# The norm of the gathered rows by TensorE and ScalarE, pair by pair, with eight row gathers moved one phase on

## What was changed

For each pair, four transposes turn the rows of H into PSUM, ScalarE copies them out, one product with `center` (identity less mean) centres them, ScalarE squares, one product with `mean` averages, ScalarE makes the inverse deviation as exp(-0.5 ln(var + eps)), VectorE does the maximum with zero and the scaling, four transposes turn back, and ScalarE adds 1e-7 into H. Up to pair 20 two pairs overlap; from pair 21 on (`first`) a pair is finished before the next is placed and begun. PRE goes from 2 to 1, so that eight of the 16 own-row gathers go from the sort phase to layer 0. The clearing of used semaphores (`retire`) is called at the start of layer 0/1 as well.

```diff
-            for q, cs in enumerate(groups):
-                norm_act(g, act, act_in, act_out, q + 1, len(cs) * CH, t[q % 2])
-                if q in placed_at:
-                    place(placed_at[q])
+            def flatten(q):
+                act.wait_ge(turned, q + 1)
+                act.copy(xT[:, 0:n], psA[:, 0:n]).then_inc(flat, 1)
+            def squares(q):
+                act.wait_ge(centred, q + 1)
+                act.activation(square[:, 0:n], psC[q % 2][:, 0:n], ACT.Square).then_inc(squared, 1)
+            def invert(q):
+                act.wait_ge(averaged, q + 1)
...
+                act.activation(inverse[:, 0:n], psV[:, 0:n], ACT.Ln, bias=g.eps[:, :]).then_inc(inverted, 1)
+                act.wait_ge(inverted, 2 * q + 1)
+                act.activation(inverse[:, 0:n], inverse[:, 0:n], ACT.Exp, scale=-0.5).then_inc(inverted, 1)
+            def put(q):
+                act.wait_ge(returned, q + 1)
+                act.wait_ge(akept[q % 2], 16 * (q // 2 + 1))
+                act.activation(rows, psB[:, 0:n], ACT.Identity, bias=tiny[:, :]).then_inc(filled, 1)
+            act.preload_act_table_set("natural_log_exp_and_others")
+            for q in range(pairs + 1):
+                if q >= first:
+                    invert(q - 1)
+                    put(q - 1)
+                    if q < pairs:
+                        place(q)
+                if q < pairs:
+                    flatten(q)
+                if 0 < q < first:
+                    invert(q - 1)
+                if q < pairs:
+                    squares(q)
+                if 0 < q < first:
+                    put(q - 1)
...
+            for q in range(pairs + 1):          # TensorE
+                if q >= first:
+                    average(q - 1)
+                    turn_back(q - 1)
+                if q < pairs:
+                    turn(q)
+                if 0 < q < first:
+                    average(q - 1)
+                if q < pairs:
+                    centre(q)
+                if 0 < q < first:
+                    turn_back(q - 1)
...
-            for q in range(len(groups)):
-                centre(q)
+            for q in range(pairs):              # VectorE
+                v.wait_ge(inverted, 2 * (q + 1))
                 if q:
-                    scale(q - 1)
-            scale(len(groups) - 1)
+                    v.wait_ge(returned, q)
+                v.scalar_tensor_tensor(hT[:, 0:n], psC[q % 2][:, 0:n], 0.0, inverse[:, 0:n], ALU.max, ALU.mult).then_inc(scaled, 1)
...
-    g.PRE, g.DELTA = 2, N + CH
+    g.PRE, g.DELTA = 1, N + CH
```

More of the change, by code:

```diff
@@ L630, in order_edges @@
     E, W, N = g.E, g.W, g.N
-    NE, NG = 4, 4
-    groups = [range(i, min(i + NG, g.NCH)) for i in range(0, g.NCH, NG)]
+    NE = 4
     pairs = -(-g.NCH // 2)
@@ L635, in order_edges @@
     NO, turned_back, first = 4, 8, 21
-    placed_at = {1: 21, 4: 22, 7: 23, 9: 24}
     S0 = 112
     FULL, REST = g.FULL, g.REST
-    assert len(groups) == 13
     with Phase(g, "sort") as ph:
         padded, blank, loaded, dgot, made, chain = (ph.sem(n) for n in ("padded", "blank", "loaded", "dgot", "made", "chain"))
-        rgot, paid = ph.sem("rgot"), ph.sem("paid")
+        rgot, paid, filled = ph.sem("rgot"), ph.sem("paid"), ph.sem("ln_filled")
         decoded, kept, back, ends, edged = (ph.sem(n) for n in ("decoded", "kept", "back", "ends", "edged"))
@@ L648, in order_edges @@
         akept = [ph.sem(f"akept{i}") for i in range(2)]
-        act_in, act_out = ph.sem("ln_in"), ph.sem("ln_out")
+        able, turned, flat, centred, squared, averaged, inverted, scaled, returned = (
+            ph.sem("ln_" + n) for n in ("able", "turned", "flat", "centred", "squared", "averaged", "inverted", "scaled", "returned"))
         key = ph.sb("key", [SR, G2, SF], I32)
@@ L658, in order_edges @@
         before, after = ph.sb2("before", [P, 1]), ph.sb2("after", [P, 1])
[L659 to L663, removed]
+        xT, square, inverse, hT = (ph.sb("ln_" + n, [P, 512]) for n in ("xT", "square", "inverse", "hT"))
+        tiny = ph.sb("tiny", [P, 1])
+        psA, psV = ph.ps("ln_psA"), ph.ps("ln_psV")
         space = H[:, :, :].rearrange("p w f -> p (w f)")
@@ L669, in order_edges @@
         join = Join(ph, g, net, space[:, free * 2 * CH * D:])
+        psC, psB = [ph.ps("ln_psC"), join.psR], join.ps
         weights = Weights(ph, g, a)
@@ L681, in of_pair, with flat_rows @@
             return slice(2 * q * CH, min(2 * q + 2, g.NCH) * CH)
-        def of_group(q):
-            return slice(groups[q][0] * CH, (groups[q][-1] + 1) * CH)
+        def flat_rows(q):
+            cols = of_pair(q)
+            return space[:, cols.start * D:cols.stop * D], (cols.stop - cols.start) * D
         @block.sync
@@ L757, in _, with turn, centre, average @@
             weights.tensor(pe)
+            def turn(q):
+                rows, n = flat_rows(q)
+                pe.wait_ge(hcopied, 2 * (q + 1))
+                if q:
+                    pe.wait_ge(flat, q)
+                for i in range(n // P):
+                    ins = pe.transpose(psA[:, i * P:(i + 1) * P], rows[:, i * P:(i + 1) * P], g.ident[:, :])
+                ins.then_inc(turned, 1)
+            def centre(q):
+                n = flat_rows(q)[1]
+                pe.wait_ge(flat, q + 1)
+                if q >= 2:
+                    pe.wait_ge(scaled, q - 1)
+                pe.matmul(psC[q % 2][:, 0:n], g.center[:, :], xT[:, 0:n], start=True, stop=True).then_inc(centred, 1)
+            def average(q):
+                n = flat_rows(q)[1]
+                pe.wait_ge(squared, q + 1)
+                pe.matmul(psV[:, 0:n], g.mean[:, :], square[:, 0:n], start=True, stop=True).then_inc(averaged, 1)
+            def turn_back(q):
+                n = flat_rows(q)[1]
+                pe.wait_ge(scaled, q + 1)
+                if q:
+                    pe.wait_ge(filled, q)
+                for i in range(n // P):
+                    ins = pe.transpose(psB[:, i * P:(i + 1) * P], hT[:, i * P:(i + 1) * P], g.ident[:, :])
+                ins.then_inc(returned, 1)
+            pe.wait_ge(able, 1)
+            for q in range(pairs + 1):
[10 more added lines that the diff above has]
+                    turn_back(q - 1)
         @block.scalar
@@ L797, in _ @@
             act.dma_start(QA[:, :], g.qa_lin.rearrange("(p w) -> p w", w=W)).then_inc(qback, 16)
-            for q, cs in enumerate(groups):
-                norm_act(g, act, act_in, act_out, q + 1, len(cs) * CH, t[q % 2])
-                if q in placed_at:
-                    place(placed_at[q])
+            def flatten(q):
+                n = flat_rows(q)[1]
+                act.wait_ge(turned, q + 1)
+                act.copy(xT[:, 0:n], psA[:, 0:n]).then_inc(flat, 1)
+            def squares(q):
+                n = flat_rows(q)[1]
+                act.wait_ge(centred, q + 1)
+                act.activation(square[:, 0:n], psC[q % 2][:, 0:n], ACT.Square).then_inc(squared, 1)
+            def invert(q):
+                n = flat_rows(q)[1]
+                act.wait_ge(averaged, q + 1)
+                if q:
+                    act.wait_ge(scaled, q)
+                act.activation(inverse[:, 0:n], psV[:, 0:n], ACT.Ln, bias=g.eps[:, :]).then_inc(inverted, 1)
+                act.wait_ge(inverted, 2 * q + 1)
+                act.activation(inverse[:, 0:n], inverse[:, 0:n], ACT.Exp, scale=-0.5).then_inc(inverted, 1)
+            def put(q):
+                rows, n = flat_rows(q)
+                act.wait_ge(returned, q + 1)
[16 more added lines that the diff above has]
+                    put(q - 1)
             act.wait_ge(qback, 16)
+            act.wait_ge(filled, pairs)
         @block.vector
@@ L811, in _ @@
             v.memset(early[:, 0:11 * W], 0.0).then_inc(blank, 1)
-            filled = weights.clear(v)
+            done_clearing = weights.clear(v)
+            link(v.memset(tiny[:, :], 1e-7))
             net.top(v, link)
@@ L861, in _ @@
             v.sem_inc(ranked, 1)
-            weights.finish(v, filled)
+            weights.finish(v, done_clearing)
+            v.sem_inc(able, 1)
             flag_segments(g, v, link, K[1], B, before[1], after[1], edged, 16 * 4)
[L865 to L885, removed]
-            for q in range(len(groups)):
-                centre(q)
+            for q in range(pairs):
+                n = flat_rows(q)[1]
+                v.wait_ge(inverted, 2 * (q + 1))
                 if q:
-                    scale(q - 1)
-            scale(len(groups) - 1)
+                    v.wait_ge(returned, q)
+                v.scalar_tensor_tensor(hT[:, 0:n], psC[q % 2][:, 0:n], 0.0, inverse[:, 0:n], ALU.max, ALU.mult).then_inc(scaled, 1)
 def norm_dve(v, link, act_in, act_out, count, x, n, t, out, between):
@@ L1321, in _ @@
             pool.iota(line[:, 0, :], [[1, SF]], base=0, channel_multiplier=SF).then_inc(numbered, 1)
+            retire(g)
             for c in range(g.NCH):
```

## What the kernel has to compute

```python
h = jnp.maximum(_layernorm(x, axis=-1), 0.0)        # (x - mean) / sqrt(var + 1e-5), per row of 32
x = x + _L0_gnn_ref(h, edge_index, ...)             # edge_msg = relu(h[src]) + 1e-7; softmax per target; MLP
h = jnp.maximum(_layernorm(x, axis=-1), 0.0)
x = x + _L1_gnn_ref(h, ...)
...
```

## The kernel as it stood

| what | number |
|---|---|
| VectorE busy, of the span | 4423.0 us (74%) |
| GpSimd busy, of the span | 4412.4 us (74%) |
| TensorE, ScalarE busy | 2201.3 us (37%), 1588.4 us (27%) |
| 1010 to 1112 us (the norm): VectorE, ScalarE, GpSimd, TensorE busy | 80.76, 6.35, 78.61, 0.00 us |
| 1507 to 1603 us (end of layer 0): TensorE busy, granted clock | 86.87 us, 1.00 |
| 1603 to 1700 us (start of layer 0/1): TensorE busy, granted clock | 22.31 us, 0.50 |
| own-row gathers of layer 0 (376): busy, idle between | 370.7 us, 118.7 us |
| pair gathers within 1009 to 1112 us (53): mean | 1172 ns |

### One profiled run, no edit

One profiled execution on the slowest core, in us unless ns is written; L12 is line 12 of the kernel. 1 busy time (PEld: TensorE's weight loads), 2 busy tenths in 40 slices (PEclk: granted clock), 3 DMA queues, 4 the chain that ended last, 5 costly groups with the idle time before them and its releaser, 6 DMA issues. The chain is left out here.

```text
span 5993.6 us, 39982 instructions
## 1 busy us (share of the span) xinstructions
PE 2201.3 (37%) x7947; PEld 1448.7 (24%) x7947; DVE 4423.0 (74%) x8572; ACT 1588.4 (27%) x2988; POOL 4412.4 (74%) x4331
## 2 busy tenths in 40 slices
PE   0000000000622351003666777533357767775221
PEld 0000000000511120002444566433334334343110
DVE  9999997899488779997998788666756756664110
ACT  0000000222411130112332333355545545553000
POOL 7777777777777747775776777577767767775777
PEclk9999999999855565556887788655579988986555
DMA  2111111111388731234443344477757757784110
GB/s 46 29 31 36 29 27 31 25 26 25 90 121 121 105 76 39 67 91 129 108 111 95 55 63 66 69 100 99 99 76 83 92 74 82 87 85 80 48 48 19
DMA packets 641274, 417.04 MB, mean 70 GB/s; under 512 B 358465, under 2 KB 591764, under 8 KB 640263
## 3 DMA queue, kind: packets, MB, share of 16 engines
q0 software_dynamic: 138736, 87.60, 23.7%
q1 hardware_dynamic: 481724, 292.72, 16.7%
q10 hardware_dynamic: 20570, 34.17, 1.6%
HBM read 229.23 MB, written 187.55 MB: 70 GB/s over the span
## 5 line engine op out<-in xcount | busy, mean ns | idle before, releaser
L1015 POOL DMA_INDIRECT gin_ring<-tab,QB x784 | 792.7, 1011 | 242.9 <-issue 238.1
L1015 POOL DMA_INDIRECT c_ring<-tab,QB x784 | 779.1, 994 | 243.5 <-issue 238.4
L2015 PE MATMUL c_psU<-spline,c_hzT 97*128 97x288 f32 x1568 | 559.0, 506 | 228.5 <-DVE c_V L1970 221.1
L1705 POOL DMA_INDIRECT nodes<-H,a_out x392 | 410.3, 1047 | 162.0 <-issue 119.2
L1015 POOL DMA_INDIRECT sort_ring<-xe_tab,b_place x392 | 424.3, 1082 | 122.7 <-issue 119.2
L1015 POOL DMA_INDIRECT c_ring<-a_tab,b_place x392 | 394.7, 1007 | 154.3 <-issue 105.4
L1015 POOL DMA_INDIRECT sort_ring<-in_x_dram,sort_raw x392 | 416.2, 1062 | 119.9 <-issue 119.2
L1015 POOL DMA_INDIRECT l_ring<-agg_tab,QA x392 | 406.1, 1036 | 119.3 <-issue 119.3
L2938 POOL DMA_INDIRECT out_dram<-out_rowr,b_out x392 | 387.8, 989 | 140.9 <-issue 119.2
L1015 POOL DMA_INDIRECT l_ring<-in_x_dram,a_own x376 | 370.7, 986 | 118.7 <-issue 114.3
L2015 PEld LDWEIGHTS c_psU<-spline,c_hzT 97*128 97x128 f32 x1568 | 345.2, 235 | 361.3 <-issue 196.9
(11 more groups left out here) (607 smaller groups left out, 7759.9 us busy)
## 6 DMA issues: line engine op xcount, KB each, us to landing
a_tab<-l_rows SPq DMA_DIRECT2D x49, 468.0 KB, 3.1
tab<-c_rows SPq DMA_DIRECT2D x147, 128.0 KB, 2.1
x_lin<-c_ring SPq DMA_DIRECT2D x49, 256.0 KB, 3.2
c_din<-dst_lin SPq DMA_DIRECT2D x98, 128.0 KB, 2.9
c_ring<-tab SPq DMA_DIRECT2D x98, 128.0 KB, 3.1
c_ring<-tab,QB POOLq DMA_INDIRECT x784, 3.5
dst_lin<-c_yd SPq DMA_DIRECT2D x98, 128.0 KB, 3.2
c_xin<-x_lin SPq DMA_DIRECT2D x98, 128.0 KB, 4.6
```

Of the source, the lines that this page charges most:

```text
L1015: pool.indirect_dma_start(out=ring[:, at + j, :], out_offset=None, in_=table, in_offset=bass.IndirectOffsetOnAxis(ap=idx[:, w:w + 1], axis ...
L1705: pool.indirect_dma_start(out=g.nodes2, out_offset=bass.IndirectOffsetOnAxis(ap=A.out[:, w:w + 1], axis=0), in_=Z[:, w, :], in_offset=None ...
L2015: ins = pe.matmul(self.psU[i % 2][:, t, 0:288], self.hzT[c % 2][:, (2 * i + t) * P:(2 * i + t + 1) * P], w[:, :, :].rearrange("p o j -> p ...
```

## Expected

The prediction took the new norm chain to end the sort phase and GpSimd's gathers to end layer 0: 27 us later start plus 10 us longer layer 0, 37 us slower, 6019 us, range 5996 to 6052.

## Timing with the edit

Run time went up by 0.66%.

The changed kernel takes 6023.05 us (median of 4 runs, 6019.29 to 6028.11) against 5981.22 us before: ratio 1.0066, 95% interval 1.0054 to 1.0079, some 42 us slower. The profiled executions took 6025.4 and 5995.4 us, 30 us apart; the one of before lies 14 us above its median, so their spans understate the difference. At the start of layer 0/1 the two traces are 41.6 us apart.

What follows compares the result with a forecast made beforehand.

Steps and rivals of the forecast that it cites:

- GpSimd ends the sort phase and layer 0 before the change: Kernel before: GpSimd's last own-row gather at 1109 us ends the norm stage; its last at 1598.5 us ends layer 0.
- 81 us of VectorE work removed buy nothing: Norm stage: some 81 us of VectorE work goes, replaced by a three-engine chain, while GpSimd's gathers end the stage.
- 4.3 us for an overlapped round, 91 us for 21 pairs: Norm up to pair 20: estimated 4.3 us a pair, 21 pairs in about 91 us, to 1101 us.
- 8.5 us for a pair of the tail, 36 us for its three whole pairs and a half: Norm, pairs 21 to 24 without overlap: about 8.5 us each, 36 us with the last half pair.
- half the clock only as a case for the whole loop: New norm loop: at half TensorE's clock products double and the time goes towards 6060 us; no separate chance given.
- Layer 0 starts 27 us later: Start of layer 0: the norm ends near 1137 us, layer 0 starts near 1140 us, 27 us later than before.
- 10 us for eight gathers in layer 0: Layer 0: eight moved gathers at 1.25 us each lengthen it by 10 us, on the path that ends it.
- The other side, a chain that overlaps so well that GpSimd still ends the phase, 5968 us: Sort phase: GpSimd ends it near 1088 us, layer 0 ends 14 us earlier, 5968 us; chance of faster 0.08.

## Review

### Why the prediction was right in sign and size, and which step was off

The kernel was forecast to become 37 us slower, at 6019 us; it became 42 us slower, at 6023 us. The main cause is the order of the norm's last four pairs, each finished before the next is begun on a chain through TensorE, ScalarE and VectorE: with those pairs overlapped like the others, and nothing else altered, the kernel took 5993.1 us in place of 6023.1 us, and layer 0 started 15.8 us after the put of pair 20 (ScalarE's last step of that pair) instead of 42.8 us. The second cause is the eight gathers: put back into the sort phase they shorten layer 0 from 499.2 to 490.7 us. Both repairs together were not run; by an estimate from these two traces they would leave 3.4 us.

- *GpSimd ends the sort phase and layer 0 before the change.* Right. With the gathers moved alone and the old norm kept, layer 0 started 10.5 us earlier, lasted 8.7 us longer, and the time was the same (5981.4 against 5981.7 us, 0.9999).
- *81 us of VectorE work removed buy nothing.* Right. VectorE was not what ended the phase. A gather beside the norm fell from a mean of 1172 to 944 ns, so that GpSimd was through at 1087.3 us, but it then stood idle for 59.4 us. The Trainium skill, "SBUF — State Buffer", section "SBUF: two separate sides", says that VectorE operations in some modes lock GpSimd out of a shared port, which holds up the descriptors of its DMAs. The trace of the kernel before fits that in part: in VectorE's full groups a gather that meets VectorE's addition of 1e-7 ends 0.12 to 0.13 us after it, and one beside the subtraction of the mean takes 1.87 or 1.88 us, while those beside the sums and the squaring take 0.94 to 0.96 us; in which mode each of these runs is not shown.
- *4.3 us for an overlapped round, 91 us for 21 pairs.* Right: a round took 4.12 us, and with the slow first round the 21 pairs took 91.0 us, from the first copy at 1012.99 us to the end of the last of these puts.
- *8.5 us for a pair of the tail, 36 us for its three whole pairs and a half.* This step missed. A whole pair took 11.43 us. The forecast counted the steps at TensorE's full clock and named half the clock only as a case for the whole loop. It was granted 0.50 in the tail alone, after TensorE had worked for 1.10 of the 4 us before; the two products went from 1.1 to 2.1 us each and every four transposes from 0.66 to 1.1 us. With products of constants, read by nothing, between the steps the clock stayed at 1.00 and a pair took 8.63 us. So the price of the chain was right for the clock assumed, and 2.8 us a pair were left out. The sum had a second slip, the other way: at 8.5 us a pair, three pairs and a half one come to some 30 us and not 36. From the end of pair 20's put to the end of pair 24's it was 41.5 us in the changed kernel and 31.8 us with the clock kept. So some 4 us too many in the sum hid part of the 9.7 us that the clock cost, and that the forecast came within 5 us is partly luck.
- *Layer 0 starts 27 us later.* It was 33.2 us: 5.5 us more from the tail and 3.0 us from a norm that began at 1013 us in this trace and not at 1010 us, less 2.4 us because layer 0 followed the last put after 0.6 us and not 3 us.
- *10 us for eight gathers in layer 0.* A little high: 8.4 to 8.7 us in the traces. The gathers themselves take the 10 us, but with them the last rows reach SyncE's store sooner. The store follows the start of the last gather by 2.3 to 2.4 us with 384 gathers in layer 0 (four traces) and by 3.8 and 3.9 us with 376 (two traces), and layer 0/1 starts 2.2 us after the store in all six. With 376 gathers ScalarE issues its last store of layer 0 within that gap; that this store holds the rows up is likely, but not shown.
- *The other side, a chain that overlaps so well that GpSimd still ends the phase, 5968 us.* It did not come, and the overlap to the very end shows how far off it was: the norm then still ends last, layer 0 starts at 1116.3 us, 3.4 us later than before, and the kernel is 0.2% slower than before with its moved gathers. The 5968 us also left out the 3.8 us that lie between the end of GpSimd's last gather and the start of layer 0 in the kernel before.

Two things stay open. The six traces differ by up to 3.4 us in where the norm begins (its table load at 1008.27 to 1011.70 us), ahead of everything that the change touches; no run here shows why. And the change's clearing of semaphores at the start of layer 0/1 was not tried alone: GpSimd's first gather there comes 2.0 us after its first instruction and not 0.7 us, while ScalarE's first square root comes 18.9 us after it and 19.0 us before the change, so that no cost shows there.

### What to carry to other kernels

Taking work off a busy engine pays only where that engine ends the phase: look for what arrives last at the barrier, and for what the new engines need one after another. A chain across engines has to be priced by its latency where nothing overlaps it, here 8.6 us for a pair that costs 4.1 us overlapped, and TensorE's steps in such a stretch at the lower clock unless the trace shows it kept busy. Work moved across a barrier was free here while the same engine ended both sides, and cost 8.5 us when the norm ended the first: when another change makes an engine wait, move the work back into its idle time.

### What was not expected of the hardware

The granted clock of a stretch in which TensorE has hardly worked does not tell its speed. Stretches of layer 0 ahead of its MLP, first of the kernel before, then of the kernel after:

```profile
1112.00:1507.00 395.00, 19.55 (x72) 10.87 (x72) 354.99 (x590) 110.87 (x32) 301.49 (x303) 1.00 0.13 25
```

```profile
1146.00:1540.00 394.00, 19.56 (x72) 10.88 (x72) 354.80 (x590) 110.82 (x32) 301.24 (x303) 0.50 0.12 25
```

The same 72 records take 19.55 us at a shown clock of 1.00 and 19.56 us at 0.50; that alone could also mean that such small operations do not hang on the clock. But the first product of the new norm, with 1.00 shown, takes the time of one at 0.50 (2.07 us in the tail):

```profile
1013.00:1021.00 8.00, 6.13 (x13) 2.86 (x14) 0.69 (x1) 3.56 (x6) 6.17 (x7) 1.00 0.17 30
```

```profile
1013.63 2.08 PE L771 MATMUL sort_ln_psC<-sort_ln_xT,center 128*128 128x512 f32 x2 [35.95 <-ACT sort_ln_xT L844]
```

It seems, though no run here shows it outright, that 1.00 is also shown ahead of the first recorded change of the clock, while the engine runs at 1.2 GHz. The Trainium skill, "TensorE: Matmul & The Clock Gate", section "Part 1: The HAM clock gate", says that the throttled state is the default and that activity releases it; the durations agree (2.08 us for the first product, 1.02 to 1.13 us for those from 1021 to 1100 us), the clock shown does not. So the clock is best read from the durations of like operations.
